# Layers h1, h2 and w3 of a feed-forward block as block products with seven multiplications instead of eight

### What does this kernel compute?

```
x = layernorm(x + attention(x))            # x: (8, 2048, 1024), retention with decay, 16 heads
h = silu(x @ w1.T * s1) * (x @ w2.T * s2)  # 1024 -> 4096
h = gelu(h @ h1.T * h1_s)                  # 4096 -> 4096, h1 entries in {-1, 0, 1}
h = gelu(h @ h2.T * h2_s)                  # 4096 -> 4096
x = layernorm(x + h @ w3.T * w3_s)         # 4096 -> 1024
```

### What does the change do?

In each half, a weight matrix is cut into four blocks (A11, A12, A21, A22: output features by input features) and its activations too (B11, B12, B21, B22: features by tokens, 512 each). A group is one row of 128 output features of the upper half together with its partner in the lower half, for both 512-token columns: before, eight products of 16 matmuls; after, seven, each between a sum or difference of weight blocks and a sum or difference of activation blocks. There are 36 groups in each half. VectorE forms five sums of weight blocks (128x2048) a group, ahead of the group that uses them, and four sums of activation blocks (128x512) a group for the next layer, and combines the products out of three PSUM banks. The activation sums of rows 0 to 14 of h1 and h2 are stored to DRAM and read back when the products of the layer's last group have freed their places. The normalised rows are also kept in DRAM for the residual. The statistics of the last layer norm are gathered by VectorE and ScalarE and summed over partitions by one f32 matmul each. The core of the diff:

```diff
+B22, B11, T1, T4, T3, T7, T6 = range(7)
+NP = 7
+GROUPS = [("h1", m) for m in range(16)] + [("h2", m) for m in range(16)] + [("w3", m) for m in range(4)]
+NG = len(GROUPS)
+PLACE = {("h1", 0): (0, 1, 2, 3, 4, 5, 6), ("h2", 0): (7, 8, 2, 0, 1, 3, 4), ("w3", 0): (5, 6, 2, 7, 8, 0, 1),
+         ("h1", 1): (0, 1, 2, 5, 6, 7, 8), ("h2", 1): (3, 4, 2, 0, 1, 5, 6), ("w3", 1): (7, 8, 2, 3, 4, 0, 1)}
+ROWS_AT = {0: 3, 1: 5}
+NEXT = {"h1": "h2", "h2": "w3"}
+PAIR_A = {0: ((2, 7), (3, 8), (1, 9)), 1: ((8, 7), (9, 2), (1, 3))}
+ROUND = (0, 4, 5, 6)
...
+def unit_of(tb, g, role):
+    if role in ("A11", "A12", "A21"):
+        if g == 0 and role == "A21":
+            return 10
+        return PAIR_A[tb][("A11", "A12", "A21").index(role)][g % 2]
+    if g == 0 and role == "A22":
+        return 11
+    return ROUND[(g + ("A22", "S5", "S2", "S1").index(role)) % 4]
...
+            q.wait_ge(d_xs, 64)
+            for tb in range(2):
+                for li, kind in enumerate(("h1", "h2")):
+                    k = 2 * tb + li
+                    for m in range(15):
+                        q.wait_ge(v_th, 16 * k + m + 1)
+                        q.dma_start(out=spd[k, :, m, :], in_=unit(10 + m % 2)).then_inc(d_sp[m % 2], 16)
+                    q.wait_ge(d_sp[0], 16 * 8 * (k + 1))
+                    q.wait_ge(d_sp[1], 16 * 7 * (k + 1))
+                    G = tb * NG + 16 * li + 15
+                    for j, (o, done) in enumerate(((T4, 1), (T3, 2), (T7, 4), (T6, 5))):
+                        q.wait_ge(p_pr, NP * G + done)
+                        q.dma_start(out=place(PLACE[NEXT[kind], tb][o], 0, 15),
+                                    in_=spd[k, :, :, j * 512:(j + 1) * 512]).then_inc(d_rl[j], 16)
+                for m in range(4):
+                    if m > 0:
+                        q.wait_ge(v_r, 16 * tb + 4 * m)
+                    q.dma_start(out=unit(10).rearrange("p (w c t) -> p w c t", w=2, c=2),
+                                in_=x1r[:, 2 * tb:2 * tb + 2, m::4, :]).then_inc(d_res, 16)
+                if tb == 0:
+                    for i, u in enumerate(XU):
+                        q.wait_ge(p_pr, NP * 35 + (1 if i == 3 else 0))
+                        q.dma_start(out=unit(u), in_=x1d[:, 8192 + i * 2048:8192 + (i + 1) * 2048]).then_inc(d_xu, 16)
+                store_rows(4 + 2 * tb)
+                store_rows(5 + 2 * tb)
...
+            def load_block(tb, i, role):
+                kind, m = GROUPS[i]
+                g.dma_start(out=unit(unit_of(tb, i, role)), in_=block_of(kind, m, role)).then_inc(d_a[role][i % 2], 16)
...
+                for j in range(32):
+                    if j == 24:
+                        if tb == 0:
+                            g.wait_ge(v_m, 2 * NCH)
+                            g.wait_ge(v_qt, NCH)
+                            g.wait_ge(v_kw, NCH)
                         else:
-                            g.wait_ge(p_dn, AT[("h2", 1, 31, 1)] + 1)
-                            g.dma_start(out=panel_buf(k), in_=src[ot]).then_inc(d_w3[j], 16)
-                        k += 1
+                            g.wait_ge(v_nrm, 48)
+                        for role in ("A11", "A12", "A21", "A22"):
+                            load_block(tb, 0, role)
+                    panel(tb * 32 + j)
+                g.wait_ge(p_dn, ENDS[tb])
+                for role in ("A11", "A12", "A21"):
+                    load_block(tb, 1, role)
+                for i in range(1, NG):
+                    if i > 1:
+                        g.wait_ge(p_pr, NP * (G0 + i - 1))
+                        for role in ("A11", "A12", "A21"):
+                            load_block(tb, i, role)
+                    g.wait_ge(p_pr, NP * (G0 + i - 1) + 1)
+                    load_block(tb, i, "A22")
...
+                elif kind in ("lm", "lq") and tl[1] >= 4:
+                    n = tl[1]
+                    t.wait_ge(v_ac if kind == "lm" else v_q, 14 * ((n - 4) // 2) + 13 + n % 2)
+                    mm = t.matmul(bank, ONESF, (ACC if kind == "lm" else ACCQ)[n % 2], start=True, stop=True)
...
+            def products(tb, g):
+                kind, m = GROUPS[g]
+                G = tb * NG + g
+                Y, W, X = banks(G)
+                first = m == 0
+                hh = gh(tb, g)
+                if G % NG < 2:
+                    for i in range(3):
+                        t.wait_ge(ev[3 * (G % 2) + i], UEND[tb][3 * (G % 2) + i])
+                elif GROUPS[g - 2][0] == "w3":
+                    t.wait_ge(v_r, 16 * tb + 4 * (m - 1))
+                else:
+                    t.wait_ge(s_g, 4 * (hh - 1))
+                for k, (bank, role, o) in enumerate(((Y, "S5", B22), (W, "S2", B11), (X, "S1", T1), (Y, "A22", T4),
+                                                     (W, "A11", T3), (Y, "A12", T7), (W, "A21", T6))):
+                    if k < 3:
+                        t.wait_ge(v_s, 5 * G + k + 1)
+                    elif k == 3:
+                        t.wait_ge(v_c, 5 * G + 1)
+                        t.wait_ge(d_a["A22"][g % 2], 16 * (18 * tb + g // 2 + 1))
+                    elif k == 4:
+                        t.wait_ge(d_a["A11"][g % 2], 16 * (18 * tb + g // 2 + 1))
+                    elif k == 5:
+                        t.wait_ge(v_c, 5 * G + 2)
+                        t.wait_ge(v_s, 5 * G + 4)
+                    else:
+                        t.wait_ge(v_c, 5 * G + 3)
+                        t.wait_ge(v_s, 5 * G + 5)
+                    u = unit_of(tb, g, role)
+                    for c in range(16):
+                        if first and kind == "h1":
+                            if c == 0 and k == 0:
+                                t.wait_ge(v_tu, 16 * tb + 15)
+                            if c == 15 and k == 0:
+                                t.wait_ge(v_tu, 16 * tb + 16)
+                        elif first:
+                            if c == 0 and k == 0:
+                                t.wait_ge(s_g, 4 * (hh - 1))
+                            if c == 0 and k == 2:
+                                t.wait_ge(v_t1, 2 * tb + (1 if kind == "h2" else 2))
+                            if c == 0 and k > 2:
+                                t.wait_ge(d_rl[k - 3], 16 * (2 * tb + (1 if kind == "h2" else 2)))
+                            if c == 15 and k < 2:
+                                t.wait_ge(s_g, 4 * hh)
+                            if c == 15 and k == 2:
+                                t.wait_ge(v_th, hh)
+                        mm = t.matmul(bank, unit(u, c * 128, 128), opnd(kind, tb, o, c), start=(c == 0 and k < 3),
+                                      stop=(c == 15), skip_group_check=True)
+                    mm.then_inc(p_pr, 1)
...
+                    if ot >= 16 and th == 1:
+                        b11, b22 = opnd("h1", tb, B11, i), opnd("h1", tb, B22, i)
+                        for src in ((i, 0), (i, 1), (i + 16, 0), (i + 16, 1)):
+                            v.wait_ge(*evac(AT[("u", tb, src[0], src[1], 1)]))
+                        v.tensor_tensor(opnd("h1", tb, T1, i), b11, b22, ALU.add)
+                        v.tensor_tensor(opnd("h1", tb, T4, i), b11, TB21, ALU.subtract)
+                        v.tensor_tensor(opnd("h1", tb, T3, i), b22, TB12, ALU.subtract)
+                        v.tensor_tensor(opnd("h1", tb, T7, i), TB21, b22, ALU.add)
+                        v.tensor_tensor(opnd("h1", tb, T6, i), b11, TB12, ALU.add).then_inc(v_tu, 1)
+            def sum_s5(tb, g):
+                v.wait_ge(d_a["A11"][g % 2], 16 * (18 * tb + g // 2 + 1))
+                v.wait_ge(d_a["A12"][g % 2], 16 * (18 * tb + g // 2 + 1))
+                if g > 0:
+                    v.wait_ge(p_pr, NP * (tb * NG + g - 1) + 2)
+                v.tensor_tensor(unit(unit_of(tb, g, "S5")), unit(unit_of(tb, g, "A11")), unit(unit_of(tb, g, "A12")),
+                                ALU.add).then_inc(v_s, 1)
+            def sum_s2(tb, g):
+                v.wait_ge(d_a["A21"][g % 2], 16 * (18 * tb + g // 2 + 1))
+                v.wait_ge(d_a["A22"][g % 2], 16 * (18 * tb + g // 2 + 1))
+                if g > 0:
+                    v.wait_ge(p_pr, NP * (tb * NG + g - 1) + 3)
+                v.tensor_tensor(unit(unit_of(tb, g, "S2")), unit(unit_of(tb, g, "A21")), unit(unit_of(tb, g, "A22")),
+                                ALU.add).then_inc(v_s, 1)
+            def sum_s1(tb, g):
+                if g > 0:
+                    v.wait_ge(p_pr, NP * (tb * NG + g - 1) + 4)
+                v.tensor_tensor(unit(unit_of(tb, g, "S1")), unit(unit_of(tb, g, "A11")), unit(unit_of(tb, g, "A22")),
+                                ALU.add).then_inc(v_s, 1)
+            def differences(tb, g):
+                a12, a21 = unit(unit_of(tb, g, "A12")), unit(unit_of(tb, g, "A21"))
+                v.tensor_tensor(a12, unit(unit_of(tb, g, "A22")), a12, ALU.subtract).then_inc(v_s, 1)
```

(269 more changed lines are left out.)

211 lines of the change are left out of this document (120 added, 91 removed).

### What did one profiled run look like?

One profiled execution on the slowest core, in us unless ns is written; L12 is line 12 of the kernel. 1 busy time (PEld: TensorE's weight loads), 2 busy tenths in 40 slices (PEclk: granted clock), 3 DMA queues, 4 the chain that ended last, 5 costly groups with the idle time before them and its releaser, 6 DMA issues.

```text
span 2818.5 us, 31526 instructions; the slowest of 8 cores (2815.9 to 2818.5 us)
## 1 busy us (share of the span) xinstructions
PE 2769.1 (98%) x13568; PEld 1259.0 (45%) x13568; DVE 371.8 (13%) x554; ACT 436.4 (15%) x635; POOL 132.0 (5%) x245
## 2 busy tenths in 40 slices
PE   7999999999999999999999999999999999999997
PEld 3444444444444444444444444444444444444443
DVE  2455543200000000000001142100000000000004
ACT  3233322110100001000000331100011000110011
POOL 2000000000000000000000000000000000000000
PEclk9999999999999999999999999999999999999998
DMA  9343444454444444444443355644444444444441
GB/s 155 68 90 51 86 89 70 85 94 78 80 76 75 75 75 75 75 78 79 78 79 61 60 111 99 104 76 75 75 75 75 76 78 79 79 79 75 75 75 60
DMA packets 52552, 225.24 MB, mean 80 GB/s; under 512 B 4928, under 2 KB 9152, under 8 KB 33984
## 3 DMA queue, kind: packets, MB, share of 16 engines
q0 software_dynamic: 42768, 205.54, 42.8%
q1 hardware_dynamic: 9648, 17.69, 1.9%
HBM read 420.34 MB, written 8.39 MB: 152 GB/s over the span
## 4 chain that ended last, share of the span: by engine, by line
PE 97%; DMA 1%; DVE 1%; issue 1%; ACT 1%; POOL 0%; DVEq 0%; ACTq 0%; POOLq 0%
PE PS L404 71%; PE PS L394 16%; PE PS L363 3%; PE PS L380 2%; PE PS L371 2%; PE PS L385 1%; PE PS L479 1%; DMA R<-wT 1%; PE PS L445 1%; PE PS L442 1%; PE PS L414 0%; PE PS L428 0%; PE PS L457 0%; ACT R L733 0%; ACT X1T L730 0%
## 5 line engine op out<-in xcount | busy, mean ns | idle before, releaser
L404 PE MATMUL PS<-R,PB 128*128 128x512 bf16 x8960 | 1934.4, 379 | 0.0
L404 PEld LDWEIGHTS PS<-R,PB 128*128 128x128 bf16 x8960 | 876.7, 98 | 1057.2
L394 PE MATMUL PS<-X1T,PB 128*128 128x512 bf16 x2048 | 444.9, 379 | 0.0
L723 ACT ACTIVATE R<-PS,CFS 128x512 bf16<-128x512 f32 x256 | 175.9, 687 | 1577.0 <-PE PS L404 1577.0
L394 PEld LDWEIGHTS PS<-X1T,PB 128*128 128x128 bf16 x2048 | 199.6, 98 | 239.7
L569 DVE SCALAR_TENSOR_TENSOR R<-PS,CFS,X1T 128x512 f32<-128x512 f32 x32 | 24.0, 751 | 1959.5 <-PE PS L404 1959.5
L715 ACT ACTIVATE TMPA<-PS,CFS 128x512 f32<-128x512 f32 x128 | 87.7, 687 | 315.1 <-PE PS L394 315.0
L564 DVE SCALAR_TENSOR_TENSOR R<-PS,CFS,TMPA 128x512 bf16<-128x512 f32 x128 | 96.0, 750 | 295.0 <-PE PS L394 274.7
L363 PE MATMUL PS<-X1T,PB 128*128 128x512 bf16 x384 | 89.5, 386 | 0.0
L308 POOL DMA_DIRECT2D PB<-h2p x64 | 33.8, 528 | 850.1 <-PE PS L404 850.1
L308 POOL DMA_DIRECT2D PB<-h1p x64 | 33.8, 529 | 795.1 <-PE PS L404 744.1
(11 more groups left out here) (68 smaller groups left out, 626.7 us busy)
## 6 DMA issues: line engine op xcount, KB each, us to landing
PB<-h1p POOLq DMA_DIRECT2D x64, 1024.0 KB, 9.2
PB<-h2p POOLq DMA_DIRECT2D x64, 1024.0 KB, 9.1
PB<-w POOLq DMA_DIRECT2D x64, 512.0 KB, 5.3
PB<-w3p POOLq DMA_DIRECT2D x12, 1024.0 KB, 9.3
R<-xT SPq DMA_DIRECT2D x32, 256.0 KB, 5.8
yT<-R SPq DMA_DIRECT2D x32, 256.0 KB, 3.0
R<-outT POOLq DMA_DIRECT2D x3, 2048.0 KB, 20.5
PB<-wT POOLq DMA_DIRECT2D x8, 512.0 KB, 34.1
```

The source lines that it names most:

```text
L394: mm = t.matmul(bank, pb[:, o:o + 128], xs(2 * tb + th, c), start=(c == 0), stop=(c == 7))
L404: mm = t.matmul(bank, pb[:, c * 128:c * 128 + 128], h1b(c, th) if kind == "h2" else ub(c, th), start=(c == 0), stop=(c == 31))
L723: s.activation(h1b(ot, th) if kind == "h1" else ub(ot, th), bank, AF.Gelu, scale=cf("s1h" if kind == "h1" else "s2h", ot, 1)).then_inc(don ...
```

### How long did it take before?

| | us |
|---|---|
| median of three runs | 2822.93 |
| lowest, highest run | 2822.23, 2959.68 |
| the profiled execution's span | 2818.5 |
| its cores, shortest to longest span | 2815.9 to 2818.5 |
| TensorE busy with matmuls | 2769.1 (98%) |
| VectorE, ScalarE busy | 371.8 (13%), 436.4 (15%) |
| TensorE's share of the chain that ended last | 97% |

### What was predicted before the run?

TensorE was taken to bound the kernel where the change acts. 2823 us less 248 for matmuls, plus 60 (ordinary groups), 32 (layer changes), 10 (w3) and 15 (end), gave 2692; predicted 2685 us, between 2600 and 2775.

### Faster or slower?

The edit saved 4.6% of the run time.

The changed kernel takes 0.954 of the time of the kernel before (95% interval 0.952 to 0.956), 2692 to 2694 us against 2822.

What follows compares the result with a forecast made beforehand.

Steps and rivals of the forecast that it cites:

- 248 us removed, all on the path: Three layers, TensorE: matmuls fall from 9216 to 8064, 1152 fewer at 0.2156 us each, saving 248 us.
- 60 us lost in ordinary groups: Sixth product's combination, behind the sum needing the fourth block, ready at 18.1 us against 17.25: 0.9 us in most groups.
- 8 us at each of four layer changes, 32 us: Reading back 7.9 MB of sums needs 24 us of all engines beside the weights; 8 us allowed per change.
- 10 us for VectorE's longer chains in w3: w3 groups: twelve more f32 operations of 0.7 us on VectorE; 10 us allowed for the eight groups.
- 15 us for the longer end: Kernel end: both last layer norms stand behind the last product, where only one did; 15 us more.
- The way to slower that was named: Blocks 2 us later and 2.4 us sums stretch every group over 4 us: some 2920 us; over 2% slower, chance 0.07.

### Why was the prediction right, and which of its terms were not?

**Main cause.** The kernel got faster because TensorE bounds these layers and 1152 of 9216 matmuls are gone, 248 us at the 0.2156 us that each took before (0.2159 after). It gained 130 us, from 2823 to 2693: about half is given back, 116 us of it in the groups themselves, as TensorE's waits, and slower products behind the long ones, in two places that have to do with transfers: 43.5 us in 64 ordinary groups, where the sixth product waits for a combination of VectorE's, and 72.3 us in the four pairs of groups around a layer change. With both removed (two weight sums moved behind the combinations that TensorE waits for, and one of fifteen rows of the stored sums read back) the kernel took 2595 us, which is what the matmul count, a longer end and that edit's own 12 us give.

The forecast was 2823 - 248 + 60 + 32 + 10 + 15 = 2692 us, called 2685 without a reason; measured were 0.954 of 2822.6, 2693 us. Its direction and its mechanism held; that the sum came out to the microsecond is luck, since its terms missed in both directions, by +40 us at the layer changes and by -17, -7 and -6 us in the others.

- **248 us removed, all on the path: right.** Undisturbed groups take 24.17 us, where 24.15 were reckoned.
- **60 us lost in ordinary groups, because the combination for the sixth product stands in VectorE's order behind a sum that waits for the fourth weight block: right in kind, somewhat too large.** It measured 43.5 us on the slowest core. The sum began 16.0 us after the group's start in the mean of 62 ordinary groups (16.2 was reckoned) and took 1.22 us (1.2). The fourth block is not asked for at the group's start, as was reckoned, but 3.6 us later in the group that was followed; the DMA engines were still full with the others then, so the landing came out right. The loss was 0.7 us a group in the mean, with waits from none to 2.2. With the two sums moved behind the combinations, and no byte less transferred, 0.8 us of it was left; with half of each weight block loaded, none in the groups that these blocks fed. The Trainium skill, in "VectorE: DVE Perf Modes", section "The perf-mode tier table (the rule you actually need)", gives 1224 ns for a tensor_tensor of 2048 bf16 elements in SBUF; the trace agrees with 1225 ns.
- **8 us at each of four layer changes, 32 us: the term that failed, by more than half.** It measured 72 us, 18 at each. The traffic was reckoned about rightly (24 us of all DMA engines; the trace has 28 with one store); the step that failed was to let most of it pass beside the weights at 8 us a change, without a reason. In the 66.5 us around the first change the queue of the stored sums filled 42.4% of all DMA engines and that of the weights 35.7%, 28 and 24 us, together 52 us where TensorE would have passed through in 48.3. And the last weight block had to land well before that: the sum that needs it would have had to start some 39 us into the two groups (an estimate: the sixth product of the second is due at 41.4 us, and in an ordinary group it follows the start of the sum by 2.1). It started at 55.9 us; 2.6 us later the sixth product began, and the last two products took 8.1 us, in part at a lower clock, which makes the 66.5. With one of fifteen rows read back two such groups took 49 us and the kernel 2629 us; with the read-back asked for 10 us earlier they took 66 as before; with the two weight sums moved behind the combinations, 67. Whether another order of requests would help is open: weight blocks asked for ahead of the read-back were not tried.
- **10 us for VectorE's longer chains in w3: next to nothing.** The second to fourth group of w3 take 24.2 us in both halves; in the first, TensorE waits 2.8 us, both halves together, for the combination that stands behind a residual.
- **15 us for the longer end: 8.6.** After the last product 33.6 us pass, 25.0 before: both rows are normalised at the end, but 10 matmuls stand in that stretch where 18 stood, and VectorE is busy for 28.1 us of it (18.0 before).

Added up, 2818.5 - 248 + 43.5 + 72.3 + 8.6 gives a span of 2695 us; measured were 2692.1, and where the other 3 us went was not looked for.

The way to slower that was named (blocks 2 us later and sums of 2.4 us, 2920 us) had the right joint and sizes that did not come: the sums ran at 1.22 us.

### What carries over to other kernels?

An operation that TensorE is about to need should not stand, on its engine, behind one that waits for a transfer: the wait for the transfer becomes TensorE's, though the engine has time to spare: over five ordinary groups VectorE was busy 44% of the time and the DMA engines 53%. When work moves from matmuls to extra operands, compare the transfers of each stretch with TensorE's time there, not over the span, and ask by when the last of them must have landed: here the mean DMA share was about half, and the cost sat where 52 us of transfers met 48 us of products. Undo two costs alone and together; after one is gone, the same wait can come back under another's name.

### What did the runs show of the hardware that was not expected?

The longer waits at the layer changes also lowered the granted clock: over the first group of h2 it averaged 0.85, with a wait of TensorE of 9.4 us in it, where the group after it, with a wait of 1.2 us, ran at 1.00. Behind the wait of 4.3 us in the group before it, 5.6 us ran at 0.50, the lower of the two levels (1.2 GHz), with the weight loads 0.43 us apart. So these waits cost some more than their own length, some 15 us over the four layer changes. The issue of a read-back of 1920 KB occupied the issuing queue for 8 us in the median and up to 14.9, where the store of 512 KB took 0.32.
